# New times for the orders of work of a pipelined attention stage

### Which function is being tuned?

```python
q = jnp.einsum('bte,fe->btf', x, Wq).reshape(b, t, H, D).transpose(0, 2, 1, 3)   # k, v alike
attn = jnp.einsum('bhtd,bhsd->bhts', q, k) * scale
attn = attn + rel_emb[buckets].transpose(2, 0, 1)[None]
attn = jax.nn.softmax(jnp.where(causal[None, None], -jnp.inf, attn), axis=-1)
out = jnp.einsum('bhts,bhsd->bhtd', attn, v).transpose(0, 2, 1, 3).reshape(b, t, H * D)
return jnp.einsum('btf,ef->bte', out, Wo)
```

### What was edited?

The list of times is laid out anew: chunks stand 0.85 and 0.43 units apart instead of 1 and 0.5, exp has the time n + 1.0 instead of n + 0.9, the reciprocal and the scaling n + 1.5 instead of n + 1.05, and the emptying of `outs` 0.05 behind the last PV instead of 0.05 ahead of it. The pieces moved by `moved` are sorted by their moved time, and ties by name. SyncE's loads and moves get times in the same list instead of a program of their own. The exp of a row waits for the last turned chunk of the group two before, instead of the chunk that used its own buffer last. `last_hi` and `last_lo` have two buffers each instead of one. VectorE's emptying of `outs` waits for the output projection of the turn before.

```diff
-            timed += [(n, "scores", n), (n + 0.9, "exp", n), (n + 1.05, "scale", n)]
+            timed += [(n, "scores", n), (n + 1.0, "exp", n), (n + 1.5, "scale", n)]
+        def chunk_time(m):
+            G, j = chunks[m]
+            return 4 * G + 6.1 + j * (0.43 if G % 2 else 0.85)
...
+        for m in range(NCH):
+            t, after = chunk_time(m), (1.2 if chunks[m][0] % 2 else 1.4)
+            timed += [(t, "turn", m), (t + after, "pv", m)]
         for G in range(GROUPS):
-            after = 1.2 if G % 2 else 1.4
-            for j in range(4 * (G % 2) + 4):
-                m = first_of[G] + j
-                t = 4 * G + 6.1 + (j / 2 if G % 2 else j)
-                timed += [(t, "turn", m), (t + after, "pv", m)]
-            timed += [(t + after - 0.05, "out", G)]
+            timed += [(chunk_time(last_of[G]) + (1.2 if G % 2 else 1.4) + 0.05, "out", G)]
...
+        timed += [(-20.0, "w_load", 0), (-17.75, "w_high", 0)]
+        timed += [(21.6, "wo_load", 0)]
+        timed += [(-15.5, "near_load", 0), (0.8, "near_load", 1)]
+        for stage in range(3):
+            timed += [(-9.0 + 1.2 * stage, "move", (0, stage)), (8.5 + 1.2 * stage, "move", (1, stage))]
...
             for t, kind, arg in timed:
-                shift = -int(t // SPAN)
-                events.append((t + moved.get((eng, kind), 0) + shift * SPAN, kind, arg, shift))
+                at = t + moved.get((eng, kind), 0)
+                shift = -int(at // SPAN)
+                events.append((at + shift * SPAN, kind, arg, shift))
...
             def exp(it, n, b, k):
-                before = first_of[n // 4] + 4 * g + r - NCH // HEADS
-                act.wait_ge(s_tr, it * NCH + NCH + before + 1)
+                G = n // 4
+                if G >= 2:
+                    act.wait_ge(s_tr, at_tr(it, last_of[G - 2]))
+                else:
+                    act.wait_ge(s_tr, at_tr(it - 1, last_of[GROUPS + G - 2]))
...
-            def out_sum(it, G, b, k):
+            def out_add(it, G, b, k):
+                if G < 2:
+                    dve.wait_ge(s_mr, pair1_index(b, k, 5 + 2 * G) + 1)
...
-        last_hi = sb("last_hi", [P, 2 * P], F32R)
-        last_lo = sb("last_lo", [P, 2 * P], F32R)
+        last_hi = [sb(f"last_hi{g}", [P, 2 * P], F32R) for g in range(2)]
+        last_lo = [sb(f"last_lo{g}", [P, 2 * P], F32R) for g in range(2)]
```

More of the change, by code:

```diff
@@ L922 @@
 NEAR = 2 * P
-FAR_REL = 2 * P
 MASKED = 2.0 ** 100
@@ L954, in attention @@
         w_raw = sb("w_raw", [P, DK, WCOLS])
+        wo = [sb(f"wo{j}", [P, DM]) for j in range(BODY)]
         near = [sb(f"near{n}", [P, SEQ]) for n in range(HEADS)]
-        wo = [sb(f"wo{j}", [P, DM]) for j in range(BODY)]
         Q = [[sb(f"q{j}{h}", [P, SEQ], F32R) for h in range(2)] for j in range(BODY)]
@@ L962, in attention @@
         q_swap = sb("q_swap", [DH, SEQ], F32R)
-        MOVES = 9
+        MOVES = (5, 3, 1)
         V = [sb(f"v{j}", [P, NB, 2, 2, DH], F32R) for j in range(BODY)]
         v_stage = sb("v_stage", [P, NB, 2, DH])
-        probs = [[sb(f"probs{g}{r}", [P, (4 * g + r + 1) * P]) for r in range(4)] for g in range(2)]
+        probs = [sb(f"probs{i}", [P, (i + 1) * P]) for i in range(2 * 4)]
         pt_hi = [sb(f"pt_hi{i}", [P, CH], F32R) for i in range(PTS)]
         pt_lo = [sb(f"pt_lo{i}", [P, CH], F32R) for i in range(PTS)]
-        last_hi = sb("last_hi", [P, 2 * P], F32R)
-        last_lo = sb("last_lo", [P, 2 * P], F32R)
+        last_hi = [sb(f"last_hi{g}", [P, 2 * P], F32R) for g in range(2)]
+        last_lo = [sb(f"last_lo{g}", [P, 2 * P], F32R) for g in range(2)]
         low = sb("low", [P, UNITS])
@@ L1006, in attention @@
         s_rc = sem("recip_ready")
[L1007 to L1010, removed]
+        s_sc = sem("probs_scaled")
+        s_tr = sem("probs_turned")
+        s_th = sem("probs_high_ready")
+        s_tl = sem("probs_low_ready")
         s_pv = sem("pv_done")
         s_ol = sem("out_low_ready")
-        s_os = sem("out_sum_ready")
+        s_oa = sem("out_added")
         TURNS = NPAIR // BODY
@@ L1021, in attention, with row_of @@
         first_of = [chunks.index((G, 0)) for G in range(GROUPS)]
+        last_of = [first_of[G] + 4 * (G % 2) + 3 for G in range(GROUPS)]
+        def row_of(m):
+            G, j = chunks[m]
+            return max(0, j - 4 * (G % 2))
         tasks = ([("k", 1, 0), ("k", 1, 1), ("q", 1, 0), ("q", 1, 1)]
@@ L1034, in attention @@
         SPAN = UNITS
+        def chunk_time(m):
+            G, j = chunks[m]
+            return 4 * G + 6.1 + j * (0.43 if G % 2 else 0.85)
         timed = []
         for n in range(UNITS):
-            timed += [(n, "scores", n), (n + 0.9, "exp", n), (n + 1.05, "scale", n)]
+            timed += [(n, "scores", n), (n + 1.0, "exp", n), (n + 1.5, "scale", n)]
+        for m in range(NCH):
+            t, after = chunk_time(m), (1.2 if chunks[m][0] % 2 else 1.4)
+            timed += [(t, "turn", m), (t + after, "pv", m)]
         for G in range(GROUPS):
-            after = 1.2 if G % 2 else 1.4
-            for j in range(4 * (G % 2) + 4):
-                m = first_of[G] + j
-                t = 4 * G + 6.1 + (j / 2 if G % 2 else j)
-                timed += [(t, "turn", m), (t + after, "pv", m)]
-            timed += [(t + after - 0.05, "out", G)]
+            timed += [(chunk_time(last_of[G]) + (1.2 if G % 2 else 1.4) + 0.05, "out", G)]
         for m, (kind, j, c) in enumerate(tasks):
             start, pace = ((1.3, 2.0), (40.6, 0.8), (-14.7, 1.4), (-8.6, 1.8))[m // 4]
-            when = start + (m % 4) * pace
-            timed += [(when, "misc", m)]
-        timed += [(-17.75, "w_high", 0)] + [(-17.9 + c * 0.4, "w_low", c) for c in range(3)]
+            timed += [(start + (m % 4) * pace, "misc", m)]
+        timed += [(-20.0, "w_load", 0), (-17.75, "w_high", 0)]
+        for c in range(3):
+            timed += [(-17.9 + 0.4 * c, "w_low", c)]
         timed += [(8.9, "v_high", 0), (9.6, "v_low", 0), (11.4, "v_low", 1)]
+        timed += [(21.6, "wo_load", 0)]
+        timed += [(-15.5, "near_load", 0), (0.8, "near_load", 1)]
+        for stage in range(3):
+            timed += [(-9.0 + 1.2 * stage, "move", (0, stage)), (8.5 + 1.2 * stage, "move", (1, stage))]
         norm = [(8.6, "stats", 0), (9.6, "rstd", 0), (10.6, "normalize", 0), (12.3, "x_turn", 0), (12.9, "x_turn", 1),
@@ L1062, in window @@
             for t, kind, arg in timed:
-                shift = -int(t // SPAN)
-                events.append((t + moved.get((eng, kind), 0) + shift * SPAN, kind, arg, shift))
+                at = t + moved.get((eng, kind), 0)
+                shift = -int(at // SPAN)
+                events.append((at + shift * SPAN, kind, arg, shift))
             if new_batch:
                 events += [(t, kind, arg, 1) for t, kind, arg in norm]
-            for _, kind, arg, shift in sorted(events):
+            for _, kind, arg, shift in sorted(events, key=lambda e: (e[0], e[1], str(e[2]))):
                 present = {-1: prev, 0: main, 1: nxt}[shift]
@@ L1081, in window @@
                         do[kind](b + 1 if main else b, arg)
+                    elif eng == "sp":
+                        wrap = isinstance(k, int)
+                        turn = k + shift
+                        do[kind](b * TURNS + turn, arg, b + turn // TURNS if wrap else b, turn % TURNS if wrap else turn)
                     else:
@@ L1101, in head_index, with pair1_index, cols_of, high_of @@
             return b * BMISC + TURNX + k * MISC + m - (MISC - NHEAD)
-        def chunk_buffers(m):
-            G, j = chunks[m]
[L1106 to L1109, removed]
+        def pair1_index(b, k, m):
+            return b * BMISC + TURNX + NHEAD + k * MISC + m
+        def cols_of(m):
+            return slice(row_of(m) * P, CH)
+        def high_of(m):
+            G, j = chunks[m]
+            return last_hi[G % 2][:, P:] if row_of(m) == 3 else pt_hi[m % PTS][:, cols_of(m)]
+        def low_of(m):
+            G, j = chunks[m]
+            return last_lo[G % 2][:, P:] if row_of(m) == 3 else pt_lo[m % PTS][:, cols_of(m)]
+        def at_low(it, n):
+            return it * UNITS + n + 1
+        def at_exp(it, n):
+            return it * UNITS + n + 1 + 2
+        def at_rc(it, n):
+            return it * UNITS + n + 1
+        def at_sc(it, n):
+            return it * UNITS + n + 1
+        def at_tr(it, m):
+            return it * NCH + m + 1 + NCH
+        def at_th(it, m):
+            return it * NCH + m + 1
+        def at_tl(it, m):
+            return it * NCH + m + 1 + 2
+        def at_pv(it, m):
+            return it * NCH + m + 1 + PTS
+        def at_oa(it, G):
+            return it * GROUPS + G + 1 + 1
         block = ctx.enter_context(nc.Block())
@@ L1115, in _ @@
             sp.dma_start(ident[:], a["ident"]).then_inc(s_c, 16)
[L1117 to L1174, removed]
@@ new lines, in _, with w_load, wo_load @@
+            sp.wait_ge(s_go, 3)
```

(139 more changed lines are left out.)

2 lines of the change are left out of this document (1 added, 1 removed).

### What did one profiled run look like?

The page is one execution under the profiler, slowest core; times in us unless marked ns, Lnnn a source line. Parts: engine busy times, 40 slices in busy tenths (PEclk is TensorE's granted clock), DMA queues, the critical chain, the costliest instruction groups (busy, mean ns, idle before and its releaser), DMA issues. The chain is left out here.

```text
span 2272.9 us, 40834 instructions
## 1 busy us (share of the span) xinstructions
PE 1916.3 (84%) x10708; PEld 1588.8 (70%) x10709; DVE 1464.4 (64%) x3489; ACT 1291.9 (57%) x2927; POOL 746.4 (33%) x900
## 2 busy tenths in 40 slices
PE   7999746899989888989889988998999852999991
PEld 5677535777778777777777777777777622888881
DVE  5899834677788767778777778777877661222222
ACT  5877514667767657667666666666766520333330
POOL 1677722333332323333323333333233124000005
PEclk9999869899999999999999999999999975999996
DMA  8300004223322422233223322332242005332225
GB/s 187 101 1 1 1 20 94 64 66 76 79 70 49 102 62 63 65 79 75 71 49 89 84 51 66 70 84 71 49 102 54 1 15 190 123 127 88 86 88 157
DMA packets 87745, 168.82 MB, mean 74 GB/s; under 512 B 18903, under 2 KB 62712, under 8 KB 86264
## 3 DMA queue, kind: packets, MB, share of 16 engines
q1 hardware_dynamic: 73096, 152.83, 27.0%
q0 software_dynamic: 3072, 8.39, 1.1%
q10 hardware_dynamic: 11376, 5.41, 0.9%
HBM read 134.21 MB, written 21.89 MB: 69 GB/s over the span
## 5 line engine op out<-in xcount | busy, mean ns | idle before, releaser
L1199 POOL TENSOR_SCALAR probs<-probs,recip 128x128 f32<-128x128 f32 (+7 forms) x512 | 383.4, 751 | 942.4 <-DVE recip L1429 941.6
L1337 ACT ACTIVATE probs<-scores,low 128x128 f32<-128x128 f32 (+7 forms) x512 | 381.7, 746 | 137.8 <-DVE low L1424 73.3
L1345 ACT CAST pt_hi<-turned 128x512 fp32r<-128x512 f32 (+2 forms) x640 | 333.4, 521 | 134.2 <-PE turned L1262 122.3
L1424 DVE CUSTOM_DVE_ANT_0 scores<-scores,near 128x128 f32<-128x128 f32 (+7 forms) x512 | 390.3, 762 | 21.2 <-PE scores L1252 10.8
L1434 DVE TENSOR_TENSOR pt_lo<-turned,pt_hi 128x512 fp32r<-128x512 f32 (+2 forms) x640 | 384.5, 607 | 19.5 <-ACT pt_hi L1345 16.8
L1262 PE MATMUL turned<-ident,probs 128*128 128x128 f32 x2304 | 387.2, 277 | 5.9 <-DVE pt_lo L1434 5.6
L1281 PE MATMUL outs<-pt_hi,v 128*128 128x512 f32 (+2 forms) x640 | 287.3, 449 | 87.5 <-DVE o_t L1440 59.9
L1262 PEld LDWEIGHTS turned<-ident,probs 128*128 128x128 f32 x2304 | 287.8, 143 | 59.3 <-DVE pt_lo L1434 17.4
L1251 PE MATMUL scores<-k_hi,q 128*128 128x512 f32 (+2 forms) x768 | 286.3, 373 | 26.8 <-issue 17.6
L1252 PE MATMUL scores<-k_lo,q 128*128 128x512 f32 (+2 forms) x768 | 265.8, 354 | 0.0
L1282 PE MATMUL outs<-pt_lo,v 128*128 128x512 f32 (+2 forms) x640 | 237.9, 372 | 0.0
(11 more groups left out here) (253 smaller groups left out, 3708.9 us busy)
## 6 DMA issues: line engine op xcount, KB each, us to landing
weights<-in_w_moe SPq DMA_DIRECT2D x41, 2048.0 KB
k_hi<-k_hi SPq DMA_DIRECT2D x96, 256.0 KB, 2.9
k_lo<-k_lo SPq DMA_DIRECT2D x96, 256.0 KB, 4.3
w_raw<-in_w_qkv SPq DMA_DIRECT2D x16, 768.0 KB, 4.3
near<-bias_rows SPq DMA_DIRECT2D x64, 128.0 KB, 2.1
q_swap<-q SPq DMA_DIRECT2D x32, 256.0 KB, 5.0
q<-q SPq DMA_DIRECT2D x32, 256.0 KB, 4.2
q<-q_swap SPq DMA_DIRECT2D x32, 256.0 KB, 2.9
```

What stands on the lines that cost most here:

```text
L1199: nc.gpsimd.tensor_scalar(rows[:], rows[:], recip[:, n:n + 1], 1.0, ALU.mult, ALU.mult).then_inc(s_nm, 1)
L1337: nc.scalar.activation(probs[g][r][:], scores[n % 2][:, 0:width], ACT.Exp, bias=low[:, n:n + 1], scale=-1.0, accum_out=total[:, n:n + 1]). ...
L1345: nc.scalar.copy(hi[:, cols], turned[m % 2][:, out]).then_inc(s_th, 1)
L1424: nc.vector.tensor_tensor_reduce(cols, cols, near[n // NB][:, SEQ - width:], 1.0, 3.0e38, ALU.add, ALU.min, low[:, n:n + 1]).then_inc(s_lo ...
```

### How fast was the old version?

| what | value |
|---|---|
| time, median of 3 runs (lowest to highest) | 2272.12 us (2271.42 to 2276.26) |
| the profiled execution, time and span | 2274.72 us, 2272.9 us |
| TensorE matmul, busy | 1916.3 us (84%) |
| VectorE, busy | 1464.4 us (64%) |
| ScalarE, busy | 1291.9 us (57%) |
| GpSimd, busy | 746.4 us (33%) |
| granted TensorE clock, mean | 0.932 |

### What did the forecast say?

The prediction took TensorE to set the pace in attention, with only its idle time to win: 2272 - 34 (emptied bank) + 10 (low half), about 2248 us, range 2195 to 2290.

### Faster or slower?

The edit cost 10.3% of the run time.

The changed kernel takes 2504.81 us, the median of 3 runs (2501.54 to 2513.41), against 2272.12 us before: a ratio of 1.1026, with a 95% interval of 1.0979 to 1.1074. It is 233 us slower where 24 us faster was forecast. The profiled execution has a span of 2511.5 us and a mean granted clock of 0.909.

What follows compares the result with a forecast made beforehand.

Steps and rivals of the forecast that it cites:

- TensorE sets the pace, so what can be won is its idle time: Attention stage: TensorE busy 358.17 of 400 us; no matmul is removed, so little beyond its idle time can be won.
- The wait for the emptied bank loses two thirds, 30 us of 44.9: First PV matmul of a group, waiting for VectorE to empty `outs`: about 1.3 us more per group, 34 us over attention.
- Closer chunks add about 10 us on the low half: Wide groups' chunks at 0.43 units instead of 0.5: TensorE's 24.1 us wait on `pt_lo` should grow by about 10.
- The reciprocal behind the next row's minimum: VectorE's queue: its 79.0 us of waits go and the row's exp comes forward; not TensorE's time, so counted as nothing.
- The way to slower that was named: First exp of 64 wide groups waits for an earlier group: some 60 us more, about 2300 us; slower overall 0.26.

### Why was the prediction wrong?

The main cause of the 233 us is the closer chunks, 0.85 and 0.43 units apart instead of 1 and 0.5: put alone into the kernel before they cost 168 us (2440.73 against 2272.39), and taken back in the changed kernel, with its scaling and its exp's wait already put back, they gave 132.0 us (2363.71 to 2231.70). The second cause is a dropped factor of 1.0 in GpSimd's scaling of the probabilities, 50.5 us alone in the kernel before and 125.6 us in the new order. Taken back one after the other the parts close the sum: 2504.8 less 125.6 (scaling), 15.5 (the exp's wait for a whole group) and 132.0 (spacing) is 2231.7, so all else in the change is worth about 41 us of gain. The shares depend on the order in which the parts are taken back, as the two prices of the scaling show.

- "TensorE sets the pace, so what can be won is its idle time": as a bound on the gain no run speaks against it, but it hid the loss. 42 us idle in 400 us of attention says nothing of how little slack the order leaves; it became 71 us. Nor did the prediction ask what waits do to the clock, of which it said only that it is already 0.95. The same 10,708 matmuls took 1994.2 us instead of 1916.3, at a mean granted clock of 0.909 instead of 0.932, so of 239 us between the profiled spans 78 are longer matmuls and 161 are idle time.
- "The wait for the emptied bank loses two thirds, 30 us of 44.9": the number was right (it fell by 28.1 us, to 16.8), but the reason only in part, and so by luck. With the closer chunks, and so the longer gap, alone in the kernel before the wait was 43.7 us; with the old gap and the rest of the change, scaling and exp's wait put back, it was 26.5 us. The gap took 9.0 us more off it there (17.5 us).
- "Closer chunks add about 10 us on the low half": the step that failed. Its cost was 132 to 168 us, and in other places. It looked for the cost in the PV matmuls' wait, which in fact fell from 24.1 to 4.6 us, and took the closer times as a tighter schedule, while they are an order. At 0.85 units the second chunk of an even group gets the time 4G + 6.95 (G is the group's number), just ahead of the scores at 4G + 7, so on VectorE its low half stands ahead of the next row's minimum, and that low half needs a high half which ScalarE makes only after the exp of the row before. These two exps started 3.29 us apart in the mean of 55 wide groups of the changed kernel, and 2.24 us apart with the old spacing, scaling and exp's wait. At 0.43 units a wide group's third chunk (4G + 6.96) passes the scores likewise, and three turns follow each other in two banks. Later chunks of both kinds pass scores and exps in the same way. In the changed kernel with scaling and exp's wait put back, taking the even spacing back alone gave 2283.71 us, 80.0 us less, and TensorE's wait of scores for exps fell from 70.7 to 16.2 us; the wide spacing alone gave 2297.40 us, 66.3 us less, and the wait of turns for low halves fell from 51.4 to 10.8 us. Both spacings thus carry the loss; that these very crossings do it is read from the timelines and from the distances of the exps in all groups, as no run moved single events past each other.
- The scaling was not looked at: the prediction took every instruction as keeping its length. 753 ns became 1,724, and turned chunks, which had not waited for GpSimd before, waited 70.2 us for it. GpSimd's 33% of busy time made it look harmless, but what counts is when a group's last scaling ends: with the slow form alone in the kernel before, GpSimd was busy for 53% of the span and the turns already waited 29.9 us. More than half of what the factor gave back in the new order was matmul time, 80.2 us of 139.7 between the profiled spans, at a granted clock of 0.940 instead of 0.909.
- The reciprocal behind the next row's minimum "counted as nothing": with scaling, exp wait and spacing as before the kernel with the rest of the change took 2231.70 us, 41 us under the kernel before, and ScalarE's waits of exps for the minimum fell from 56.2 to 18.9 us. That gain fits the reciprocal, for which VectorE had waited 79.0 us in all on the exp of the row before, with the next minimum behind it; the later emptying, the loads and the second buffers were in the same run and were not taken apart.
- The way to slower that was named, the exp's wait for a whole group at 60 us, exists but is small: 30.4 us in the changed kernel, 15.5 us with the scaling short.

The Trainium skill bears on the failed step: its page "PSUM — Partial Sum Buffer", section "Engine vs sequencer instructions", says that the queues of ScalarE, VectorE and GpSimd are strictly first in, first out. The trace of the changed kernel agrees: a minimum whose scores were done at 1027.57 us began at 1030.67, with VectorE idle for 2.02 us of that behind the low half.

### What carries over to other kernels?

Where times in a list only give an order, a change of spacing is read by which events change places on each engine: write out the old and new order of every queue around one unit, and look for work that now stands behind something it does not need, above all behind another engine's latest result. Read the operands of every instruction in a diff that claims to move only times, since an engine at 33% of its span can still be what ends a wait. A forecast that comes true in its own row, as the 28 us of the emptied bank did here, shows neither that its reason was right nor what the same reordering does in other rows.

### What did the runs show of the hardware?

GpSimd's multiplication of a row by one scalar takes much longer in its form with one operation than with a second factor of 1.0. The kernel after, by shape, 550 to 2000 us (busy us, mean ns):

```profile
L1245 POOL TENSOR_SCALAR probs<-probs,recip 128x1024 f32<-128x1024 f32 x55 | 156.5, 2846 | 5.4 <-DVE recip L1479 5.4
...
L1245 POOL TENSOR_SCALAR probs<-probs,recip 128x256 f32<-128x256 f32 x55 | 50.8, 924 | 87.3 <-DVE recip L1479 87.2
```

That is 1,922 ns for 768 columns more, 2.50 ns a column. In the kernel before, 550 to 1800 us, the same two shapes took:

```profile
L1199 POOL TENSOR_SCALAR probs<-probs,recip 128x1024 f32<-128x1024 f32 x56 | 63.0, 1126 | 81.3 <-DVE recip L1429 80.8
...
L1199 POOL TENSOR_SCALAR probs<-probs,recip 128x256 f32<-128x256 f32 x55 | 26.5, 481 | 100.8 <-DVE recip L1429 100.7
```

That is 0.84 ns a column: three times less for one operation more. With the factor put back the changed kernel's scaling was 746 ns in the mean, and with the factor taken from the kernel before it was 1,724 ns, so the form alone does it.

The Trainium skill's page "GPSIMD Engine Reference", section "Engine selection", calls operations with one input roughly line-rate on GpSimd. VectorE's minimum over the same rows took 1.04 ns a column in the kernel before (430 ns at 256 columns, 1,227 at 1024). Beside that pace the two-operation form agrees with the page, at 0.84 ns a column; the one-operation form, at 2.50 ns, does not, and the measurement decides.

In one place of the changed kernel TensorE's granted clock is seen to fall behind its waits. TensorE was busy for 1.65 us of the 3 between 1028 and 1031 us, at a granted clock of 0.96, while the chain of exp, high half, low half and minimum ran. In the six microseconds that followed the granted clock was 0.50, the lower of its two levels (1.2 GHz):

```profile
1031.00:1037.00 6.00, 4.54 (x12) 3.27 (x13) 2.44 (x10) 1.72 (x5) 6.00 (x4) 0.50 0.33 89
```

A matmul of 512 columns in the projections took 0.63 us there, against 0.39 or 0.40 us at a clock of 1.00 between 1021 and 1023 us of the kernel with spacing, scaling and exp's wait as before.
